# Message phase of a graph kernel: the one-hot transposed in 16 bits, record loads split

### What does this kernel compute?

```python
x = x + _L0_gnn_ref(_layernorm(x, axis=-1), edge_index, edge_attr_64, ...)

def _L0_gnn_ref(h, edge_indices, edge_attr, W1, b1, W2, b2, W_ih, b_ih, W_hh, b_hh):
    row, col = (edge_indices[0], edge_indices[1])
    edge_in = jnp.concatenate([h[row], h[col], edge_attr], axis=-1)
    msg = jax.nn.relu(edge_in @ W1.T + b1) @ W2.T + b2
    agg = jax.ops.segment_sum(msg, row, num_segments=h.shape[0])
    ...                                   # GRU cell on agg and h
```

### Which lines change?

A new ScalarE instruction casts each one-hot to 16 bits (`thin`), and TensorE turns that copy with a 16-bit identity into a 16-bit PSUM tile. ScalarE's packing of the attributes is gone; attributes and the last two words of the records are loaded by two transfers into tiles of their own, ten deep. All stages behind the one-hot lag one step more.

```diff
--- before.py
+++ after.py
@@ -503,21 +503,22 @@
 
     with phase(nc, shared) as a:
         w = a.sb("w1c", [2 * EA, 2, D])
-        rec = [a.sb(f"m_rec{b}", [B, 2, REC]) for b in range(U // 2)]
+        attr = [a.sb(f"m_attr{b}", [B, 2, EA]) for b in range(U // 2)]
+        tail = [a.sb(f"m_tail{b}", [B, 2, 2]) for b in range(U // 2)]
         got = [a.sb(f"m_got{b}", [B, D]) for b in range(U)]
         oh = [a.sb(f"m_oh{b}", [B, T]) for b in range(U)]
-        attr = [a.sb(f"m_attr{b}", [B, 2, EA]) for b in range(2)]
+        thin = [a.sb(f"m_thin{b}", [B, T], BF16) for b in range(4)]
         attrT = [a.sb(f"m_attrT{b}", [2 * EA, B]) for b in range(2)]
         ohT = [a.sb(f"m_ohT{b}", [T, B], BF16) for b in range(4)]
         msg = [a.sb(f"m_msg{b}", [B, D + 1]) for b in range(4)]
         p_t = [a.ps(f"m_pt{b}", [B, 512]) for b in range(2)]
-        p_oh = [a.ps(f"m_poh{b}", [T, 512]) for b in range(2)]
+        p_oh = [a.ps(f"m_poh{b}", [T, 1024], BF16) for b in range(2)]
         p_pre = [a.ps(f"m_pre{b}", [B, 512]) for b in range(2)]
         p_seg = [a.ps(f"m_seg{b}", [T, 512]) for b in range(2)]
         w_in, w_zero = a.sem("m_w_in"), a.sem("m_w_zero")
         rec_in = [a.sem(f"m_rec_in{b}") for b in range(U // 2)]
         got_in = m.indirect_sems(U)
-        packed = a.sem("m_packed")
+        thinned = a.sem("m_thinned")
         marked, turned, copied, pre, added, relued, summed, taken, cleared = (
             a.sem("m_" + s) for s in ("marked", "turned", "copied", "pre", "added", "relued", "summed", "taken", "cleared"))
         block = a.block()
@@ -534,20 +535,22 @@
                     sp.sem_inc(m.tick, 1)
                 after(sp, turned, q + 1 - U + 1)
                 sp.sem_inc(m.tick, 1)
-                sp.dma_start(rec[b][:, :, :], recs[bass.ds(q * B, 2 * B), :].rearrange("(h p) c -> p h c", h=2)
-                             ).then_inc(rec_in[b], 16)
+                two = recs[bass.ds(q * B, 2 * B), :].rearrange("(h p) c -> p h c", h=2)
+                with nc.allow_non_contiguous_dma(reason="two words of each record"):
+                    sp.dma_start(tail[b][:, :, :], two[:, :, EA:REC]).then_inc(rec_in[b], 16)
+                sp.dma_start(attr[b][:, :, :], two[:, :, 0:EA]).then_inc(rec_in[b], 16)
             pipelined(sp, EB // 2, [(0, load)], U // 2)
 
         @block.gpsimd
         def _(pool):
             def gather(k, b):
                 q = U * k + b
-                pool.wait_ge(rec_in[b // 2], 16 * (k + 1))
+                pool.wait_ge(rec_in[b // 2], 32 * (k + 1))
                 after(pool, added, q - U + 1)
                 pool.sem_inc(m.tick, 1)
                 nc.gpsimd.indirect_dma_start(
                     out=got[b][:, :], out_offset=None, in_=b_table,
-                    in_offset=bass.IndirectOffsetOnAxis(ap=rec[b // 2][:, b % 2, EA + 1:EA + 2].bitcast(U32), axis=0)
+                    in_offset=bass.IndirectOffsetOnAxis(ap=tail[b // 2][:, b % 2, 1:2].bitcast(U32), axis=0)
                 ).then_inc(got_in[b], 16)
             pipelined(pool, EB, [(0, gather)], U)
 
@@ -562,9 +565,9 @@
 
             def mark(k, b):
                 q = U * k + b
-                dve.wait_ge(rec_in[b // 2], 16 * (k + 1))
+                dve.wait_ge(rec_in[b // 2], 32 * (k + 1))
                 after(dve, summed, q - U + 1)
-                nc.vector.tensor_scalar(oh[b][:, :], m.ramp[:, 0:T], rec[b // 2][:, b % 2, EA:EA + 1], None,
+                nc.vector.tensor_scalar(oh[b][:, :], m.ramp[:, 0:T], tail[b // 2][:, b % 2, 0:1], None,
                                         ALU.is_equal).then_inc(marked, 1)
 
             def add(k, b):
@@ -580,16 +583,15 @@
                 after(dve, taken, q)
                 nc.vector.tensor_tensor(tile_of(m.acc, t), tile_of(m.acc, t), p_seg[b % 2][:, 0:D + 1],
                                         ALU.add).then_inc(taken, 1)
-            pipelined(dve, EB, [(7, take, NT - 1), (4, add), (0, mark)], U, m.src_tile)
+            pipelined(dve, EB, [(8, take, NT - 1), (5, add), (0, mark)], U, m.src_tile)
 
         @block.scalar
         def _(act):
-            def pack(k, b):
+            def narrow(k, b):
                 q = U * k + b
-                if b % 2 == 0:
-                    act.wait_ge(rec_in[b // 2], 16 * (k + 1))
-                    after(act, turned, q - 3)
-                    nc.scalar.copy(attr[b // 2 % 2][:, :, :], rec[b // 2][:, :, 0:EA]).then_inc(packed, 1)
+                act.wait_ge(marked, q + 1)
+                after(act, turned, q - 3)
+                nc.scalar.copy(thin[b % 4][:, :], oh[b][:, :]).then_inc(thinned, 1)
 
             def copy(k, b):
                 q = U * k + b
@@ -603,7 +605,7 @@
                 q = U * k + b
                 act.wait_ge(added, q + 1)
                 nc.scalar.activation(msg[b % 4][:, 0:D], msg[b % 4][:, 0:D], ACT.Relu).then_inc(relued, 1)
-            pipelined(act, EB, [(5, relu), (2, copy), (0, pack)], U)
+            pipelined(act, EB, [(6, relu), (3, copy), (1, narrow)], U)
 
         @block.tensor
         def _(pe):
@@ -613,13 +615,13 @@
 
             def turn(k, b):
                 q = U * k + b
-                pe.wait_ge(marked, q + 1)
+                pe.wait_ge(thinned, q + 1)
                 after(pe, copied, q - 1)
                 if b % 2 == 0:
-                    pe.wait_ge(packed, (U // 2) * k + b // 2 + 1)
-                    nc.tensor.transpose(p_t[b // 2 % 2][:, 0:B], attr[b // 2 % 2][:, :, :].rearrange("p h a -> p (h a)"),
+                    pe.wait_ge(rec_in[b // 2], 32 * (k + 1))
+                    nc.tensor.transpose(p_t[b // 2 % 2][:, 0:B], attr[b // 2][:, :, :].rearrange("p h a -> p (h a)"),
                                         m.ident[:, :])
-                nc.tensor.transpose(p_oh[b % 2][:, 0:B], oh[b][:, :], m.ident[:, :]).then_inc(turned, 1)
+                nc.tensor.transpose(p_oh[b % 2][:, 0:B], thin[b % 4][:, :], m.ident_b[:, :]).then_inc(turned, 1)
 
             def sum_up(k, b, t):
                 q = U * k + b
@@ -636,7 +638,7 @@
                 pe.wait_ge(relued, q + 1)
                 after(pe, taken, q - 1)
                 nc.tensor.matmul(p_seg[b % 2][:, 0:D + 1], oh[b][:, :], msg[b % 4][:, :], start=True, stop=True).then_inc(summed, 1)
-            pipelined(pe, EB, [(6, segment), (3, sum_up, NT - 1), (1, turn)], U, m.src_tile)
+            pipelined(pe, EB, [(7, segment), (4, sum_up, NT - 1), (2, turn)], U, m.src_tile)
 
 
 def steps(eng, sem, start):
```

### Where does the old version spend its time?

One profiled execution on the slowest core, in us unless ns is written; L12 is line 12 of the kernel. 1 busy time (PEld: TensorE's weight loads), 2 busy tenths in 40 slices (PEclk: granted clock), 3 DMA queues, 4 the chain that ended last, 5 costly groups with the idle time before them and its releaser, 6 DMA issues. The chain is left out here.

```text
span 3050.7 us, 52563 instructions
## 1 busy us (share of the span) xinstructions
PE 1943.8 (64%) x10366; PEld 1549.5 (51%) x10367; DVE 1656.6 (54%) x5472; ACT 993.0 (33%) x3238; POOL 1918.8 (63%) x2007
## 2 busy tenths in 40 slices
PE   0240000009999999999356999993356667666687
PEld 0110000008877877866255999993235555555455
DVE  8486000017777777756531222223668888888556
ACT  0110000005555555533120333331234444444442
POOL 0588777767766666567517777754647777777320
PEclk9985555559999999999755999996679988998899
DMA  5332222224444444520143111112234444446100
GB/s 221 93 77 40 55 49 55 55 54 130 127 116 117 117 116 116 126 98 1 62 173 91 35 35 39 35 38 57 64 88 105 105 105 106 104 105 126 21 14 29
DMA packets 340608, 251.76 MB, mean 83 GB/s; under 512 B 257227, under 2 KB 296323, under 8 KB 338098
## 3 DMA queue, kind: packets, MB, share of 16 engines
q0 software_dynamic: 82816, 146.48, 18.7%
q1 hardware_dynamic: 248628, 96.90, 12.5%
q10 hardware_dynamic: 9086, 7.53, 0.8%
HBM read 189.45 MB, written 60.54 MB: 82 GB/s over the span
## 5 line engine op out<-in xcount | busy, mean ns | idle before, releaser
L1915 POOL DMA_INDIRECT scratch_recs<-sb_rec,sb_ss_pos x416 | 433.3, 1042 | 220.4 <-issue 128.8
L1368 POOL DMA_INDIRECT sb_a_got<-scratch_table,sb_a_rec x464 | 448.6, 967 | 176.2 <-issue 113.3
L548 POOL DMA_INDIRECT sb_m_got<-scratch_b_table,sb_m_rec x440 | 417.8, 950 | 201.2 <-DVE sb_m_msg L575 96.5
L1487 PE MATMUL ps_a_po<-sb_a_got,sb_a_probT 128*125 128x258 f32 x928 | 294.8, 446 | 169.1 <-issue 128.3
L620 PE MATMUL ps_m_pt<-sb_ident,sb_m_attr 128*128 128x128 f32 x220 | 60.7, 276 | 439.4 <-DVE sb_m_oh L567 439.4
L366 POOL DMA_INDIRECT scratch_recs<-sb_sd_rec,sb_sd_pos x272 | 271.2, 997 | 95.4 <-issue 81.6
L1487 PEld LDWEIGHTS ps_a_po<-sb_a_got,sb_a_probT 128*125 128x125 f32 x928 | 180.0, 216 | 221.4 <-issue 173.3
L638 PE MATMUL ps_m_seg<-sb_m_msg,sb_m_oh 128*125 128x257 f32 x880 | 263.8, 381 | 17.9 <-issue 17.6
L628 PE MATMUL ps_m_pre<-sb_w1c,sb_m_attrT 128*128 128x256 f32 x880 | 262.6, 380 | 0.3 <-ACT sb_m_ohT L600 0.3
L620 PEld LDWEIGHTS ps_m_pt<-sb_ident,sb_m_attr 128*128 128x128 f32 x220 | 31.0, 141 | 442.3 <-DVE sb_m_oh L567 439.6
L575 DVE TENSOR_TENSOR sb_m_msg<-ps_m_pre,sb_m_got 128x256 f32<-128x256 f32 x440 | 186.8, 425 | 100.2 <-PE ps_m_pre L630 96.7
(11 more groups left out here) (330 smaller groups left out, 4610.7 us busy)
## 6 DMA issues: line engine op xcount, KB each, us to landing
scratch_recs<-sb_fs_blank SPq DMA_DIRECT2D x11, 1320.0 KB, 17.9
sb_m_rec<-scratch_recs SPq DMA_DIRECT2D x220, 66.0 KB
sb_rec<-in_edge_attr SPq DMA_DIRECT2D x26, 512.0 KB, 4.8
sb_w1s<-in_L_ffn_W SPq DMA_DIRECT2D x8, 1024.0 KB, 12.8
sb_w2s<-in_L_ffn_W SPq DMA_DIRECT2D x8, 1024.0 KB, 11.4
sb_a_got<-scratch_table,sb_a_rec POOLq DMA_INDIRECT x464
scratch_tokens<-sb_t_blank SPq DMA_DIRECT2D x7, 1024.0 KB
sb_e_tok<-scratch_tokens SPq DMA_DIRECT2D x56, 128.0 KB, 2.0
```

The source lines that it names most:

```text
L548: nc.gpsimd.indirect_dma_start(out=got[b][:, :], out_offset=None, in_=b_table, in_offset=bass.IndirectOffsetOnAxis(ap=rec[b // 2][:, b % 2 ...
L1368: nc.gpsimd.indirect_dma_start(out=got[b][:, h, :], out_offset=None, in_=table, in_offset=bass.IndirectOffsetOnAxis(ap=rec[b][:, h, 1:2].b ...
L1487: last = nc.tensor.matmul(p_o[b % 2][:, 0:HC], probT[b % 4][:, h * T:(h + 1) * T], got[b][:, h, :], start=(h == 0), stop=(h == 1))
L1915: nc.gpsimd.indirect_dma_start(out=recs, out_offset=bass.IndirectOffsetOnAxis(ap=pos[b][:, g:g + 1].bitcast(U32), axis=0), in_=rec[b][:, g ...
```

### What were the times without the change?

| | |
|---|---|
| time, median of 3 | 3058.9 us |
| the profiled execution: time, span | 3052.9 us, 3050.7 us |
| granted TensorE clock, mean | 0.842 |
| busy: PE, PEld, DVE, ACT, POOL | 1943.8, 1549.5, 1656.6, 993.0, 1918.8 us |
| message phase, first mark to last sum into the accumulator | about 679 to 1304 us |
| gathers of the phase, L548 | 440, mean 950 ns |

### What happened to the run time?

About level: a run takes 0.32% less time than it did.

| | before | after |
|---|---|---|
| time, median of 7 runs each | 3060.06 us | 3050.98 us |
| range | 3055.92 to 3061.78 | 3049.05 to 3052.47 |
| ratio | | 0.9968, 95% interval 0.9959 to 0.9977 |
| profiled execution: span | 3050.7 us | 3049.7 us |
| first to last sum into the accumulator, in the trace | 685.7 to 1304.1: 618.4 us | 687.6 to 1298.7: 611.1 us |

The account below looks back on a forecast made before the run. The prediction took TensorE to bound the message phase. It summed 3058.9 + 0 saved + up to 2 for ScalarE + 1 for the longer pipeline to 3060 to 3062, and predicted 3060 us, range 3035 to 3069.

Parts of the forecast that it names:

- TensorE sets the pace, so only what shortens its string counts: Message phase, 720 to 1280 us: TensorE busy 542.5 of 560 us, VectorE 409, ScalarE 324, GpSimd 382.
- The stall of about 0.9 us at each turn of the loop, which the change doesn't touch: TensorE's loop in the message phase: a stall of about 0.9 us per turn, taken as unchanged, so no term in the sum.
- The 16-bit transpose saves nothing, because the float weight load behind it takes 0.106 us: TensorE's blocks: segment matmul's float weight load fills today's 0.11 us slot, so blocks keep 1.30 and 1.42 us; saved 0.
- ScalarE may hold TensorE for 0.1 us after each turn, 2 us in all: After loop turns: casts of about 0.3 us bring ScalarE to 383 of 560 us; catching up costs 20 times 0.1 us.
- the strongest way to the other side: TensorE's one-hot transpose: the weight load does not bind and 23 us go, giving 3036 us; faster had chance 0.27.
- The slow end of 3072 us: Message phase blocks: ScalarE or the small transfers hold TensorE 0.03 us in each, giving 3072 us; slower had chance 0.22.
- The pipeline is one step longer, about 1 us: Message phase pipeline: one more step between the stages adds about 1 us.

### Why the prediction of no change was wrong

The main cause of the measured gain is not the 16-bit transpose and not the changed loads, but a side effect of the lags. The stages behind the one-hot were moved one step later to make room for ScalarE's cast, and with that the loops of TensorE and VectorE read 20 tile numbers at each turn instead of 21. The read on TensorE fell from 1.618 to 1.362 us, and TensorE stands still at the turn until 0.2 to 0.3 us after its end. With the later lags put into the kernel before, and nothing else, the kernel took 3050.7 us instead of 3058.1, ratio 0.9976 (0.9966 to 0.9986). The phase, counted from the first to the last sum into the accumulator, took 611.1 us, as after the whole change and 7.3 us less than before. With one unused number more in the kernel after, 5.1 of these 7.3 us came back. That run lengthened the read on TensorE and VectorE together; that TensorE's is the one that counts is read from its trace, where its wait at the turn names no other engine. The other 2.2 us is 0.11 us less at each of 20 turns, beside the length of the read; it too comes from the lags. The likely reason, that the loop now ends with one transpose ahead of the turn instead of two, was not tried apart.

Point by point:

- "TensorE sets the pace, so only what shortens its string counts": right. From 720 to 1280 us TensorE waited for no other engine before or after; its only idle time there was that at the turns, 17.5 us before and 11.5 after.
- "The stall of about 0.9 us at each turn of the loop, which the change doesn't touch": this is the step that failed. The stall was counted and then set aside, though the diff changed the very arguments that set its length. The mean time from the last transpose to the next segment matmul went from 1.145 to 0.793 us, and 20 x 0.352 = 7.0 us of the 7.3 us of the phase stand there. This term, put at nothing, gave the miss its direction and most of its size: 1 to 3 us more were forecast, and about 9 us less were measured. The time itself lay in the range of 3035 to 3069, because the range was wide and not because the turn was foreseen.
- "The 16-bit transpose saves nothing, because the float weight load behind it takes 0.106 us": right. The transpose's slot fell to 0.055 us, the segment matmul's grew from 0.43 to 0.485 us, and the blocks stayed at 1.30 and 1.42 us. With the float transpose put back into the kernel after, the phase was 611.2 us. The same saving came out in full, 23.3 us in the phase for a forecast of 440 x 0.053 = 23, once the order on TensorE put a 16-bit weight load behind the 16-bit transpose: 3029.0 us, ratio 0.9902 (0.9887 to 0.9918). The blocks were then 1.25 and 1.37 us. The same order with float transposes, on the kernel before, left them at 1.30 and 1.42 us and gave no gain, 3061.1 us instead of 3056.8, ratio 1.0016 (1.0006 to 1.0025). So the strongest way to the other side, that the weight load does not bind, was rightly kept out of the sum.
- "ScalarE may hold TensorE for 0.1 us after each turn, 2 us in all": too much. The cast took 0.306 us, as assumed, but ScalarE was busy for 357 us of the window and not for the 383 forecast, as its instructions overlap in the trace (before, they sum to 387 us and the busy time is 324). No wait of TensorE for it stands there. The lags alone, with the old packing, gave the same 611.1 us of phase as the whole change, so the cast and the doubled number of record loads (DMA share 0.51 instead of 0.46) cost nothing between the phase's first and last sum. The slow end of 3072 us, which lay outside the prediction's own range, had no part in what was measured.
- "The pipeline is one step longer, about 1 us": about the right size, but the step is the smaller part of it. From the first mark to the first sum it took 8.1 us instead of 6.5, and with the lags alone 6.7 us, so most of the 1.6 us came with the cast and the split loads.

On the weight load, the Trainium skill (TensorE: Matmul & The Clock Gate, section "LDWEIGHTS (loading the stationary operand)") gives the columns divided by 1.2 as nanoseconds, so an estimate of 107 ns for 128 columns. For float weights the trace agrees at the 2.4 GHz level: behind the transpose that was shortened to 0.055 us the float segment matmul's slot grew by 0.055 us, together 0.11 us. At the 1.2 GHz level one-column float matmuls came every 0.212 us, twice that estimate. For 16-bit weights the trace doesn't agree: in the reordered kernel a transpose and the 16-bit product behind it start 0.055 us apart, and the three products still take 0.33 us together, so the first one's weights needed no more than 0.055 us. The section "Weight-path perf modes — Fast Weight Load (FWL) and DoubleRow" of the same page of the Trainium skill says that a faster weight load is on for 128 weights that aren't float. The weights of these products have 128 columns (125x128, 16 bits), so the 0.055 us fits it, but no run here sets that mode apart.

### What carries over to other kernels?

Where a loop has no slack at its turn, read off what it does there, how many numbers it loads into registers included, and look whether that count is a multiple of four. A change that only shifts lags can change it, and a kernel that seems faster for its new arithmetic may be so for its loop. And a matmul that was made shorter saves nothing if the weight load behind it is as long as the slot was; put one whose weights load faster behind it. The change and the new order together were worth 29 us (3058.1 to 3029.0), the change as it stood about 9.

### What did the runs show of the hardware?

- The load of numbers from SBUF into an engine's registers costs about 0.25 us for a full group of four, and about as much for each number left over. On TensorE, 4 numbers took 0.34 to 0.35 us (the last load of the phase), 20 took 1.36, 21 took 1.61 to 1.62 and 24 took 1.62; on VectorE 8 took 0.61 to 0.62, 20 took 1.35, 21 took 1.60 and 24 took 1.60. In a later stage, 6 numbers on TensorE took 0.82 us and 7 on ScalarE 0.97, more than 8 on VectorE, 0.60. The first load of the phase took longer than this: 16 numbers 1.30 us on TensorE after the change and 17 numbers 1.55 before, still 0.25 apart. The last loads of the phase in the kernel before:

```profile
L57 PEldq TENSOR_LOAD <-sb_src_tile x1: 346/346/346, 1297.2 to 1297.2; - x1
L57 DVEq TENSOR_LOAD <-sb_src_tile x1: 618/618/618, 1297.2 to 1297.2; - x1
```

- A matmul is shown as started before its weights can be all there. After the change the load of the segment matmul's float weights starts with the transpose, at 902.93 us, and takes about 0.106 us (an estimate: half of the 0.212 us measured at half the clock), yet the matmul is shown from 902.99. Behind the 0.055 us transpose its two instructions took 0.485 us instead of 0.43: the wait for the weights stood inside the matmul's own time (mean 407 ns instead of 381) and not as idle time in front of it. A slot that got shorter is only a gain if the sum with the next one did too.
